# Written-out slots, next keys ahead of GpSimd's substitution, fp32 decay products and a reordered prologue in a delta-rule and mixture layer

**Profile.** The page is one execution under the profiler, slowest core; times in us unless marked ns, Lnnn a source line. Parts: engine busy times, 40 slices in busy tenths (PEclk is TensorE's granted clock), DMA queues, the critical chain, the costliest instruction groups (busy, mean ns, idle before and its releaser), DMA issues.

```text
span 587.5 us, 14342 instructions
## 1 busy us (share of the span) xinstructions
PE 516.3 (88%) x5104; PEld 398.9 (68%) x5111; DVE 439.3 (75%) x1208; ACT 421.2 (72%) x779; POOL 218.7 (37%) x513
## 2 busy tenths in 40 slices
PE   2968968997999699996899699996999799979996
PEld 2857945784688477874688467874788568856775
DVE  6669797888786868686686968676876877688675
ACT  2445629887786589674886689675986797678894
POOL 7208460287058601882048800883058400000000
PEclk9968977999999899997999989998999999999999
DMA  7810000100020002000020001000020000000000
GB/s 200 246 40 2 11 0 1 42 2 6 7 59 3 10 1 56 5 2 11 6 60 3 9 2 43 20 2 11 3 57 2 10 3 19 1 2 1 20 2 19
DMA packets 25213, 14.66 MB, mean 25 GB/s; under 512 B 9608, under 2 KB 23216, under 8 KB 25136
## 3 DMA queue, kind: packets, MB, share of 16 engines
q1 hardware_dynamic: 24784, 13.52, 8.7%
q10 hardware_dynamic: 352, 0.15, 0.1%
HBM read 10.65 MB, written 3.02 MB: 23 GB/s over the span
## 4 chain that ended last, share of the span: by engine, by line
PE 61%; DVE 14%; issue 6%; ACT 5%; DVEq 0%; ACTq 0%
PE bank L1435 23%; PE bank L1422 21%; DVE rk L974 3%; PE bank L1302 2%; ACT w1f L619 2%; DVE hp L1073 2%; DVE w1f L1073 2%; ACT w2f L615 2%; PE bank L1412 1%; DVE x_all L1054 1%; PE bank L1340 1%; PE bank L1324 1%; PE bank L1332 1%; PE bank L1322 1%; PE bank L1343 1%
## 5 line engine op out<-in xcount | busy, mean ns | idle before, releaser
L615 ACT ACTIVATE w2f<-bank,b1s 128x512 f32<-128x512 f32 x256 | 178.0, 695 | 77.9 <-PE bank L1435 66.4
L1435 PE MATMUL bank<-xp,w1p 128*128 128x512 f16 x768 | 215.9, 391 | 10.0 <-DVE w1p L893 4.1
L1073 DVE TENSOR_TENSOR w1f<-w2f,w1f 128x512 f16<-128x512 f32 x128 | 91.6, 716 | 52.2 <-ACT w1f L619 49.9
L1422 PEld LDWEIGHTS bank<-w2p,hp 128*128 128x128 f16 x1536 | 99.0, 100 | 36.4 <-issue 6.4
L1422 PEld LDWEIGHTS bank<-w2p,w1f 128*128 128x128 f16 x1536 | 96.2, 98 | 36.9 <-DVE x_all L1054 4.1
L1073 DVE TENSOR_TENSOR hp<-w2f,hp 128x512 f16<-128x512 f32 x128 | 88.8, 693 | 41.9 <-ACT hp L619 41.6
L1422 PE MATMUL bank<-w2p,hp 128*128 128x128 f16 x1536 | 109.7, 223 | 3.4 <-DVE x_all L1054 3.2
L1422 PE MATMUL bank<-w2p,w1f 128*128 128x128 f16 x1536 | 107.0, 220 | 4.5 <-DVE x_all L1054 4.5
L1435 PEld LDWEIGHTS bank<-xp,w1p 128*128 128x128 f16 x768 | 68.8, 100 | 49.9 <-issue 7.7
L1054 DVE SCALAR_TENSOR_TENSOR x_all<-bank,gates,x_all 128x128 f32<-128x128 f32 (+1 forms) x256 | 87.3, 343 | 6.1 <-issue 2.4
L438 POOL TENSOR_TENSOR Yt<-Zb,Yb 128x120 f32<-128x120 f32 (+14 forms) x210 | 83.7, 399 | 16.5
(11 more groups left out here) (215 smaller groups left out, 633.6 us busy)
## 6 DMA issues: line engine op xcount, KB each, us to landing
Zb<-lt_blocks SPq DMA_DIRECT2D x7, 512.0 KB, 4.4
x_all<-in_L_attn_out_dram SPq DMA_DIRECT2D x4, 512.0 KB, 6.8
w1f<-in_L_ffn_W_dram SPq DMA_DIRECT2D x1, 2048.0 KB, 10.8
w2f<-in_L_ffn_W_dram SPq DMA_DIRECT2D x8, 256.0 KB, 6.9
out_dram<-x_all SPq DMA_DIRECT2D x8, 256.0 KB, 2.3
lt_blocks<-LT SPq DMA_DIRECT2D x28, 16.0 KB, 1.5
x_blocks<-Yb SPq DMA_DIRECT2D x7, 64.0 KB, 1.5
XTD<-x_blocks SPq DMA_DIRECT2D x28, 16.0 KB, 1.7
```

The costliest lines, as they stand in the source:

```text
L615: act.activation(hf[u % 2], bank[UP[u % 2]][:, :], ACT.Relu, bias=b1s[:, e, c:c + 1], scale=H_SCALE).then_inc(m["hf"], 1)
L1073: dve.tensor_tensor(hp[e % 2][:, 1, c, :], hf[u % 2], hp[e % 2][:, 0, c, :], ALU.subtract).then_inc(m["hlo"], 1)
L1422: ins = pe.matmul(tl(DOWN[e % 2])[:, i, :], hp[e % 2][:, a, c, i * P:(i + 1) * P], w2p[:, w, e, c, :], start=(c == 0 and j == 0), stop=(c ...
L1435: ins = pe.matmul(bank[UP[u % 2]][:, :], w1p[:, w, e, c * P:(c + 1) * P], xp[h][:, a, :, :].rearrange("p t c -> p (t c)"), start=(j == 0), ...
```

**Starting point.**

- time, median of 3 (lowest to highest): 587.92 us (587.80 to 588.18)
- the profiled execution: its own time, its span: 589.2 us, 587.5 us
- TensorE matmuls, weight loads: 516.3 us (88%), 398.9 us (68%)
- VectorE, ScalarE, GpSimd: 439.3 us (75%), 421.2 us (72%), 218.7 us (37%)
- mean granted TensorE clock: 0.959
- chain that ended last: PE 61%, DVE 14%, issue 6%, ACT 5%

**Computes.**

```python
# delta rule, per chunk (the kernel uses chunks of 128 tokens)
cum   = cumsum(log_decay)                       # log_decay = -exp(A_log) * softplus(x @ W_alpha + dt_bias)
L     = tril(exp(cum_i - cum_j))
M     = tril(-(wk * beta) @ wk.T * L, -1)
A     = inverse(eye - M)                        # unit lower triangular solve
v_new = A @ v_scaled - A @ wk_scaled_decayed @ S
o     = rk_decayed @ S + tril(rk @ wk.T * L, -1) @ v_new
S     = chunk_end_decay * S + wk_pos @ v_new    # state carried to the next chunk
x     = x + layernorm(x) + o @ W_read.T
# mixture
probs = softmax(layernorm(x) @ Wr + br); gate = probs where the top-p mask (0.8) keeps it
h     = relu(layernorm(x) @ W1[e] + b1[e])      # 128 -> 512, all eight experts
x     = x + sum_e gate[e] * (h @ W2[e] + b2[e])
```

**Modification.** It writes the two iterations of the loop out on three engines; on GpSimd it issues the next group's key copy and decay product ahead of the substitution; it keeps one fp32 decay product in place of three bf16 parts, and sums it in one fp32 matmul; it gives the expert activations their own memory and shares `dec[1]` with `Qs`, `XTD` and `gT` between the halves; and it reorders the prologue, where the keys of chunk 1 go to ScalarE, most splits of the weights go into the first slot, and `spin` is issued at the start.

```diff
@@ memory @@
-        ldp = sb("ldp", [P, 3, G], BF16)
-        ldU = [sb(f"ldU{h}", [P, 3, TILES, P], BF16) for h in range(H)]
+        ldU = [sb(f"ldU{h}", [P, TILES, P]) for h in range(H)]
-        dec = [sb(f"dec{h}", [P, TILES, P]) for h in range(H)]
         Qs = [sb("Qs", [P, TILES, D])] * H
+        dec = [sb("dec", [P, TILES, P]), Qs[0]]
-        hf = [w2words[:, 512 * i:512 * (i + 1)] for i in range(2)]
-        hp = [w1f[:, 0:E // 2, :]...bitcast(F16)..., sb("hp1", [P, 2, FB, TILES * P], F16)]
+        hf = [w1f[:, i, :] for i in range(2)]
+        hp = [sb(f"hp{i}", [P, 2, FB, TILES * P], F16) for i in range(2)]
-        XTD = [sb(f"XTD{h}", [P, TILES, P]) for h in range(H)]
+        XTD = sb("XTD", [P, TILES, P])
@@ where the low halves of the weights are made in the first slot @@
         LATE_W1 = {9: 4, 13: 5, 17: 6, 21: 7}
         LATE_W2 = {3: 2, 7: 3, 11: 4, 15: 5, 19: 6, 23: 7}
+        LOW_1 = {1: 2, 5: 3, 10: 4, 14: 5, 18: 6, 22: 7}
+        LOW_2 = {0: 0, 3: 1, 4: 2, 8: 3, 12: 4, 16: 5, 20: 6, 24: 7}
@@ SyncE: the inverted blocks come back @@
+                if g:
+                    sp.wait_ge(att[1 - h]["XC_ps"], solved_one(n if h else n - 1, 1 - h))
@@ GpSimd @@
             def log_decays(n, h):
-                for q in range(3):
-                    ins = pool.tensor_tensor(ldU[h][:, q, :, :], upto[...], bc(ldp[:, q, ...], P), ALU.mult)
-                ins.then_inc(att[h]["ldU"], 1)
+                pool.tensor_tensor(ldU[h][:, :, :], upto[...], bc(sc["ld"][...], P), ALU.mult).then_inc(att[h]["ldU"], 1)
...
             for back, front in zip(order[2:], order[3:]):
                 carried(*back)
-                solve(*front)
                 if front != order[-1]:
                     keys(*order[order.index(front) + 1])
+                solve(*front)
@@ ScalarE, prologue and slots @@
+                    if before is None and u < 2:
+                        act.wait_ge(w1_lo, u + 1)
...
+            def read_keys(n, h):
+                act.wait_ge(norms_ready, 1)
+                if n > 0:
+                    act.wait_ge(rkT_ps, done(n - 1, h))
+                for i in range(TILES):
+                    g = n * B + TILES * h + i
+                    ins = act.activation(rk[h][:, i, :], x_all[:, n, TILES * h + i, :], ACT.Identity,
+                                         scale=sc["f"][:, g:g + 1], bias=sc["nmf"][:, g:g + 1])
+                ins.then_inc(rk_made[h], 1)
...
             att_keys(0, 0, ATT_FIRST[0])
-            pieces(0, 1)
+            att_keys(0, 1, ATT_FIRST[1])
             att_dec(0, 0, ATT_FIRST[0])
             att_v(0, 0, ATT_FIRST[0])
-            att_keys(0, 1, ATT_FIRST[1])
             att_dec(0, 1, ATT_FIRST[1])
             att_x0(0, 0, ATT_FIRST[0])
             att_v(0, 1, ATT_FIRST[1])
-            pieces(2)
+            pieces(0, 1)
             att_xt(0, 0, ATT_FIRST[0], 1)
...
-            act.wait_ge(w1_lo, E // 2)
-            act.wait_ge(w2_lo, 2)
             act.wait_ge(small_scaled, 2)
             slot((0, 0), (0, 1), (1, 0), None)
-            with act.Fori(0, N - 2) as n:
+            for n in range(N - 2):
                 slot((n, 1), (n + 1, 0), (n + 1, 1), (n, 0))
                 slot((n + 1, 0), (n + 1, 1), (n + 2, 0), (n, 1))
@@ VectorE @@
-                dve.tensor_scalar(ldp[:, 0, lo:hi], s["la"], nega[:, :], None, ALU.mult).then_inc(ld_ready, 1)
...
-                link(dve.tensor_tensor(ldp[:, 2, lo:hi], s["ldr"], ldp[:, 1, lo:hi], ALU.subtract))
...
-                        if u - 1 in LATE_W1:
-                            split_low(LATE_W1[u - 1])
-                        if u - 1 in LATE_W2:
-                            split_low_2(LATE_W2[u - 1])
+                        if u in LOW_1:
+                            split_low(LOW_1[u])
+                        if u in LOW_2:
+                            split_low_2(LOW_2[u])
...
-            weight_small()
             split_low(0)
             gates_in(1)
+            split_low(1)
             att_x1(0, 0, ATT_FIRST[0], first=True)
...
-            for e in range(1, E // 2):
-                split_low(e)
-            split_low_2(0)
-            split_low_2(1)
             att_s(0, 0, ATT_FIRST[0])
...
-            with dve.Fori(0, N - 2) as n:
+            for n in range(N - 2):
@@ TensorE @@
             pe.wait_ge(ident_ready, 1)
+            spin(14)
             pe.wait_ge(small_landed, 16 * NSMALL)
...
-                for q in range(3):
-                    pe.matmul(bank[bk[0]][:, :], after_b[:, :], ldU[h][:, q, :, :]..., start=(q == 0), stop=False)
+                pe.matmul(bank[bk[0]][:, :], after[:, :], ldU[h][:, :, :]..., start=True, stop=False)
...
-                        pe.wait_ge(w1_lo, max(e + 1, E // 2))
+                        pe.wait_ge(w1_lo, e + 1)
...
-            spin(8)
...
-            with pe.Fori(0, N - 2) as n:
+            for n in range(N - 2):
```

More of the change, by code:

```diff
@@ L96, in preln_layer @@
         after = sb("after", [P, P])
-        after_b = sb("after_b", [P, P], BF16)
         upto = sb("upto", [P, P])
@@ L108, in preln_layer @@
         sc = {k: sb("sc_" + k, [P, G]) for k in
-              ("nrm", "f", "one", "nmr", "la", "den", "mb", "num", "ld", "ldr", "dexp", "ndexp", "ced", "tail", "beta")}
+              ("nrm", "f", "one", "nmr", "la", "den", "mb", "num", "ld", "ldr", "dexp", "ndexp", "ced", "tail", "beta", "nmf")}
         s2 = {k: sb("s2_" + k, [P, 2, G]) for k in ("v", "r", "q", "z", "n", "u")}
-        ldp = sb("ldp", [P, 3, G], BF16)
         wmax = sb("wmax", [P, 8])
@@ L139, in preln_layer @@
                    w1p[:, :, :, :].rearrange("p a e f -> p (a e f)").bitcast(F32))
-        hf = [w2words[:, 512 * i:512 * (i + 1)] for i in range(2)]
-        hp = [w1f[:, 0:E // 2, :].rearrange("p e f -> p (e f)").bitcast(F16).rearrange("p (a c t) -> p a c t", a=2, c=FB),
-              sb("hp1", [P, 2, FB, TILES * P], F16)]
+        hf = [w1f[:, i, :] for i in range(2)]
+        hp = [sb(f"hp{i}", [P, 2, FB, TILES * P], F16) for i in range(2)]
         Zb = sb("Zb", [P, W, W])
@@ L165, in preln_layer @@
         gates = [sb(f"gates{h}", [P, TILES, E]) for h in range(H)]
-        gT = [sb(f"gT{h}", [E, TILES, P]) for h in range(H)]
+        gT = [sb("gT", [E, TILES, P])] * H
         bank = [ctx.enter_context(nc.psum_tensor(f"bank{i}", [P, 512], F32)) for i in range(8)]
@@ L196, in preln_layer @@
         b1T_ps, b1T_sb = sem("b1T_ps"), sem("b1T_sb")
-        stats_done = sem("stats_done")
-        rk_made, rkT_ps, rkT_sb, z_ps = (sem(s) for s in ("rk_made", "rkT_ps", "rkT_sb", "z_ps"))
+        stats_done, norms_ready = sem("stats_done"), sem("norms_ready")
+        rk_made = [sem(f"rk_made{h}") for h in range(H)]
+        rkT_ps, rkT_sb, z_ps = (sem(s) for s in ("rkT_ps", "rkT_sb", "z_ps"))
         exp_in, exp_out = sem("exp_in"), sem("exp_out")
@@ L214, in preln_layer @@
         lt_flat, z_in, solved, x_flat, solve_link = (sem(k) for k in ("lt_flat", "z_in", "solved", "x_flat", "solve_link"))
-        xtd = [sem(f"xtd{h}") for h in range(H)]
+        xtd = sem("xtd")
         block = ctx.enter_context(nc.Block())
@@ L238, in landed @@
         def landed(n, h):
-            return 16 * (P // W) * (n if h == 0 else n + 1)
+            return 16 * (P // W) * (place(n, h) + 1)
         def place(n, h):
@@ L311, in bring_back @@
                 sp.wait_ge(x_flat, 16 * (g + 1))
+                if g:
+                    sp.wait_ge(att[1 - h]["XC_ps"], solved_one(n if h else n - 1, 1 - h))
                 for r in range(P // W):
-                    sp.dma_start(XTD[h][W * r:W * r + W, :, W * r:W * r + W],
-                                 x_hbm.rearrange("(t r) (c i) -> r c t i", r=P // W, c=W)[r]).then_inc(xtd[h], 16)
+                    sp.dma_start(XTD[W * r:W * r + W, :, W * r:W * r + W],
+                                 x_hbm.rearrange("(t r) (c i) -> r c t i", r=P // W, c=W)[r]).then_inc(xtd, 16)
             sp.wait_ge(ident_ready, 1)
@@ L322, in _ @@
             lay_out(0, 1)
-            sp.wait_ge(xtd_zero, H)
+            sp.wait_ge(xtd_zero, 1)
             bring_back(0, 1)
@@ L358, in _ @@
                                pattern=[[-1, P]], channel_multiplier=1).then_inc(tri_ready, 1)
-            pool.memset(after_b[:, :], 1.0)
             pool.memset(ident_b[:, :], 0.0)
@@ L364, in _ @@
             pool.affine_select(out=ident_b[:, :], in_=ident_b[:, :], compare_op=ALU.not_equal, fill=1.0, base=0,
-                               pattern=[[-1, P]], channel_multiplier=1)
-            pool.affine_select(out=after_b[:, :], in_=after_b[:, :], compare_op=ALU.is_gt, fill=0.0, base=0,
                                pattern=[[-1, P]], channel_multiplier=1)
@@ L387, in _ @@
                 pool.memset(S[h][:, :, :], 0.0).then_inc(zero_done, 1)
+            pool.memset(XTD[:, :, :], 0.0).then_inc(xtd_zero, 1)
             for h in range(H):
-                pool.memset(XTD[h][:, :, :], 0.0).then_inc(xtd_zero, 1)
```

(107 more changed lines are left out.)

**Effect.** New time over old: 0.9601, so faster.

| | before | with the change |
|---|---|---|
| median, lowest to highest | 588.05 us (587.8 to 589.8), 4 runs | 565.84 us (563.86 to 566.99), 4 runs |
| profiled execution: time, span | 589.2 us, 587.5 us | 566.99 us, 565.3 us |
| mean granted TensorE clock | 0.959 | 0.971 |
| TensorE matmuls busy | 516.3 us (88%) | 513.6 us (91%) |

The ratio is 0.9601, with a 95% interval of 0.956 to 0.9642: 22.2 us less, of a forecast 21. TensorE does the same work in a shorter span. The kernel before has a fourth run here (589.8 us), hence a median other than the 587.92 us of three runs.

What follows compares the result with a forecast made beforehand. The prediction took TensorE, stopping for other engines, as the engine with the most work where the change acts most. Gains of 11 + 7 + 3 + 4 less 2.5 made 22.5 us; less 2 us for other waits, it forecast 567 us, range 557 to 577.

Steps and rivals of the forecast that it cites:

- The collision: Four slots: GpSimd's three decay products stretch VectorE's normalising batch from 1.11 to 3.77 us; moving them ahead gains about 11 us.
- The half clock: After the long waits for the batch TensorE runs at half clock: 1.5 to 2 us for each of four, 7 us.
- The loop: TensorE's 2.35 us standstill at the loop's back edge goes when written out; with entry and exit 3 us gained.
- The fp32 decays: Decay sum as one fp32 matmul instead of three bf16: about 0.3 us more in each of eight slots, 2.5 us lost.
- The prologue: Most later W1 and W2 splits on VectorE move into the busy first slot; of some 7 us gained, 4 kept.
- The 2 us taken off for other waits: Waits of other engines that surface once the main ones shrink: 2 us taken off the gain.

**Why the prediction was right in sum and wrong in two terms.**

It said 567 us, range 557 to 577; measured 565.84 us. The main cause of the gain is the order of GpSimd's work: its decay products no longer run beside the VectorE batch that TensorE waits for. That order alone took the kernel from 588.05 to 576.12 us.

**The collision: right, and the main cause.** The forecast was that GpSimd's decay products, running beside VectorE's normalising batch, stretch it from 1.11 to 3.77 us in four slots, and that moving them ahead of the substitution takes 11 us off TensorE's waits. With only the order of keys and substitution changed in the kernel before, the batches fell to 1.17 us, TensorE's waits for them from 24.4 to 14.8 us, and the kernel's time by 11.9 of the 22.2 us. In the whole change the waits are 13.7 us. With the whole change but the old order, the batches rose again, to 1.79 us beside the one product that is left, and the kernel took 572.15 us. The Trainium skill, page "SBUF — State Buffer", section "Who interferes with whom", says that VectorE in a two-port mode, or with two SBUF inputs against a GpSimd instruction that reads SBUF, contends with GpSimd for one port pair, which one instruction holds to its end. The trace agrees as far as durations show it: three tiles of the batch took 3.07 us beside three products of 1.01 us each, about one tile for each product. In which mode the batch ran is not in the trace.

One detail of it was wrong: the prediction put the products "into GpSimd's wait for its blocks". In the middle slots there is no such wait; the first product of the substitution started right behind the addition of the carried part, before (at 234.49 us, the addition ending at 234.45) and after. So the substitution starts later within the slot by the length of copy and product, and ends about 1 us behind the transposes (197.78 against 196.62 us) instead of 4 us ahead of them. That costs nothing, since its operations are only 0.2 us long by then and leave the batch at 1.12 us.

**The half clock: it fits the sum, and was not isolated.** The forecast was 7 us back from spells at 1.2 GHz behind the four long waits. The sum of the slots leaves room for it: they gained 18.4 us in the profile; the four waits give 4 x 2.57 = 10.3, the standstill at the loop's back edge 2.35, the longer decay matmul takes 0.27 in six of them, 1.6, so 7.4 us are left for the clock and what is small. The granted clocks agree: six windows of 10 us in the slots had 0.66 to 0.92 before, which adds up to some 20 us at 1.2 GHz, and none has after. TensorE stood still in about 3.5 us of that, so by an estimate from these windows the rest cost about 8 us. With only the order changed it had not all come back: collision and clock together gave 11.9 us there, of a forecast 18, and two spells remained (windows of 0.83 and 0.85), one behind a wait of 2.04 us for the batch, one behind the standstill of 2.17 us at the back edge.

**The loop: 3 us forecast, about 1 to 3 measured.** Writing the loops out gained 2.3 us alone (interval of the ratio 0.9936 to 1.0013, so within the noise) and 0.9 us on top of the moved keys. The 2.35 us standstill at the back edge is gone. The Trainium skill, page "Runtime: NRT & Kernel Launch", section "Instruction fetch mechanics", says that a taken branch out of the fetched window stalls the engine on a fetch; the trace agrees as far as an idle TensorE with no releaser at that place shows it.

**The fp32 decays: the wrong step, with the wrong sign.** The forecast priced them as a cost, "about 0.3 us more in each of eight slots, 2.5 us". The matmul does cost that: 0.92 us from its start to the next, against 0.65 us for the three in bf16. But put on top of moved keys and written-out loops they took the kernel from 575.24 to 567.84 us. The prediction looked at TensorE alone and left out what two thirds fewer GpSimd products do to VectorE, the very mechanism it had found in the slots: ahead of the first slot the five weight splits beside them went from 6.9 to 4.7 us, and in the middle slots TensorE's four waits of 0.4 us behind the products went. The rest of the 7.4 us goes with a higher clock in the prologue (0.83 and 1.00 in place of 0.57 and 0.84 from 30 to 50 us) and in the slots. That is not shown to come from fp32: the kernel before with its loops written out keeps bf16 and had 0.83 and 1.00 in the same windows, and the stretch up to the first slot's transposes varied by 3.4 us between executions of the same prologue. So the sign is shown, the size only in part.

**The prologue: 4 us forecast for the deferred splits, none shown.** With four splits put back ahead of the first slot, the changed kernel took 567.48 us, ratio 0.9606 against 0.9601. All of the reordering and the activations' own memory together are what lies between 567.84 us, the kernel with moved keys, written-out loops and fp32 decays, and 565.84 us, and those ratios (0.9633 and 0.9601) have intervals that overlap. The profiles' first stretches agree: 137.79 us without the reordering, 138.21 us with it.

**The 2 us taken off for other waits** were not isolated. One such wait is seen: at the start of the first slot TensorE waits 2.33 us for ScalarE's activations, where the longest such wait before was 1.36 us.

So the sum came out near because errors cancelled: a cost of 2.5 us was a gain, 7.4 us by the medians, while the 4 us of the splits did not show and the loop gave less than its 3 us on top of the moved keys. Step by step the medians fell by 11.9 us (order), 0.9 us (loops), 7.4 us (fp32) and 2.0 us (all the rest), of which only the first and third are clear of noise. That the sum came within about 1 us of the measured time is in part luck.

**What to carry to other kernels.**

Where a cheap VectorE batch sits on the path once per stage, look at what GpSimd runs at that moment: here each long GpSimd product (1.0 us) cost it 0.7 to 0.9 us, and operations of 0.2 us with gaps nothing. So put the long ones beside VectorE work that nobody waits for, and make them few. Price a change of precision on every engine that touches the data, not only on the one whose instruction gets dearer. When two suspects lie in the same slots, change one alone before crediting either. And before a higher clock is credited to a change, look for a kernel without the change that had it too.

**What the runs showed of the hardware that was not expected.**

- One GpSimd product of 1.04 us stretched a batch of four VectorE tiles by only 0.7 us (1.12 to 1.79 us), but three products stretched it by 2.65 us; and a VectorE operation on four elements took 0.62 us instead of 0.16 us beside GpSimd's key copy.
- GpSimd's short operations, 0.2 us with 0.1 us between them, left the same batch at 1.12 us. Longer ones of the same substitution did not: ahead of the first slot of the kernel before, a batch of four tiles of the same size took 1.85 us beside operations of 0.34 to 0.39 us, and one later, beside operations of 0.2 us, 1.13 us:

```profile
50.24 1.85 DVE L739 TENSOR_SCALAR rk<-x_all,mv,sc_f 128x128 f32<-128x128 f32 x4
```

- The clock fell in some executions after standstills of only about 2 us. With keys moved alone it fell to 1.2 GHz behind a wait of 2.04 us (the window from 200 to 210 us was granted 0.83) and behind the 2.17 us at the back edge (280 to 290 us, 0.85); with the loops written out as well, behind a wait of 1.95 us (320 to 340 us, 0.92 and 0.91). The first three matmuls behind the back edge took 1.46 us there, where they otherwise take 0.81 us. With the whole change waits of 1.86 us stood in the same places and no window between 100 and 500 us dipped.
